# One-hot matrices of a routing table: pair index innermost, operands 16 bits wide

### What is the reference?

```python
normed = _rmsnorm(x, norm_weight)
logits = jnp.einsum('bsd,ed->bse', normed, router_weight)     # 8 experts
probs = jax.nn.softmax(logits, axis=-1)
topk_w, topk_idx = jax.lax.top_k(probs, TOP_K)                # 2 experts for each token
topk_w = topk_w / jnp.sum(topk_w, axis=-1, keepdims=True)
combine = jnp.sum(jax.nn.one_hot(topk_idx, E, dtype=normed.dtype) * topk_w[..., None], axis=-2)
for e in range(E):                                            # hidden width 352
    gu = jnp.einsum('bsd,hd->bsh', normed, gate_up_weight[e])
    gate, up = (gu[..., :HID], gu[..., HID:])
    out_e = jnp.einsum('bsh,dh->bsd', _silu(gate) * up, down_weight[e])
    moe_out = moe_out + combine[..., e, None] * out_e
```

### What does the change do?

The pair index j becomes the innermost dimension of both one-hots, so that the 32 pairs of a column lie beside each other. Two constant tables, `slot_rows` (128 columns x 32 pairs) and `tile_rows` (40 x 32), hold each column's number once for each pair; ACT writes them at the start of the program from `iota`, 4096 and 1280 elements in each partition, ahead of the transfer of the zero row. `of_tile` and `in_tile` become 16-bit floats. As `of_tile` is now the place minus the rest, it is 128 times the tile's number, and `tile_rows` is scaled in the same way; `places` has one DVE instruction more. PE reads `slot_one` and `tile_one` of a pair with a step of 32 elements (64 bytes). DVE waits once for the tables.

```diff
+ROWS16_COLS = (P + TABLE_COLS) * TILES * TOPK
...
-        slot_one = room[:, 1, :, :].bitcast(FP16).rearrange("p a (b s) -> p (a b) s", s=P)
-        tile_one = sb("tile_one", [P, TILES * TOPK, TABLE_COLS], FP16)
+        slot_one = room[:, 1, :, :].bitcast(FP16).rearrange("p t d -> p (t d)").rearrange("p (s j) -> p s j", j=TILES * TOPK)
+        tile_one = sb("tile_one", [P, TABLE_COLS, TILES * TOPK], FP16)
...
-        place, in_tile, of_tile = (sb(n, [P, TILES * TOPK], I32) for n in ("place", "in_tile", "of_tile"))
+        place, rest = (sb(n, [P, TILES * TOPK], I32) for n in ("place", "rest"))
+        in_tile, of_tile = (sb(n, [P, TILES * TOPK], FP16) for n in ("in_tile", "of_tile"))
...
                 for j in range(TILES * TOPK):
                     if j % n == 0:
                         pe.wait_ge(one_done, nth(QUARTERS, m, j // n))
-                    mm = pe.matmul(table_ps, slot_one[:, j, :], tile_one[:, j, :], start=j == 0, stop=j == TILES * TOPK - 1)
+                    mm = pe.matmul(table_ps, slot_one[:, :, j], tile_one[:, :, j], start=j == 0, stop=j == TILES * TOPK - 1)
                 mm.then_inc(table_done, 1)
...
                 act.wait_ge(load.small_in, 64)
+                act.activation(S.slot_rows, S.iota.unsqueeze(2).to_broadcast([P, P, TILES * TOPK]), ACT.Copy)
+                act.activation(S.tile_rows, S.iota[:, 0:TABLE_COLS].unsqueeze(2).to_broadcast([P, TABLE_COLS, TILES * TOPK]), ACT.Copy,
+                               scale=float(P)).then_inc(S.rows_done, 1)
                 act.wait_ge(load.zeros, 4)
                 act.dma_start(S.rows_in[TOKENS:TOKENS + 1, :], S.zero_row[0:1, :]).then_inc(S.zero_in, 16)
...
-                ch = Chain(dve, place_order, 9, m)
+                ch = Chain(dve, place_order, 10, m)
...
                 ch.link(dve.reduce_max(place[:, :], at_one[:, :, :, :].rearrange("p t k e -> p (t k) e"), axis=AX.X))
-                ch.link(dve.tensor_scalar(of_tile[:, :], place[:, :], 7, None, ALU.arith_shift_right))
-                ch.link(dve.tensor_scalar(in_tile[:, :], place[:, :], P - 1, None, ALU.bitwise_and))
-                ch.end()
+                ch.link(dve.tensor_scalar(rest[:, :], place[:, :], P - 1, None, ALU.bitwise_and))
+                dve.tensor_tensor(of_tile[:, :], place[:, :], rest[:, :], ALU.subtract).then_inc(place_order, 1)
+                dve.tensor_copy(in_tile[:, :], rest[:, :]).then_inc(place_order, 1)
+                dve.wait_ge(place_order, 10 * (m + 1))
...
+                dve.wait_ge(S.rows_done, 1)
                 ch = Chain(dve, index_order, 6, m)
-                ch.link(dve.tensor_tensor(tile_one[:, :, :], S.iota[:, 0:TABLE_COLS].unsqueeze(1).to_broadcast([P, n, TABLE_COLS]),
-                                          of_tile[:, :].unsqueeze(2).to_broadcast([P, n, TABLE_COLS]), ALU.is_equal))
+                ch.link(dve.tensor_tensor(tile_one[:, :, :], S.tile_rows, of_tile[:, :].unsqueeze(1).to_broadcast([P, TABLE_COLS, n]),
+                                          ALU.is_equal))
                 ch.link(dve.tensor_tensor(tile_one[:, :, :], tile_one[:, :, :],
-                                          S.code.unsqueeze(2).to_broadcast([P, n, TABLE_COLS]), ALU.mult))
+                                          S.code.unsqueeze(1).to_broadcast([P, TABLE_COLS, n]), ALU.mult))
                 for q in range(QUARTERS):
                     js = slice(q * cols, (q + 1) * cols)
-                    dve.tensor_tensor(slot_one[:, js, :], S.iota.unsqueeze(1).to_broadcast([P, cols, P]),
-                                      in_tile[:, js].unsqueeze(2).to_broadcast([P, cols, P]), ALU.is_equal).then_inc(one_done, 1)
+                    dve.tensor_tensor(slot_one[:, :, js], S.slot_rows[:, :, js],
+                                      in_tile[:, js].unsqueeze(1).to_broadcast([P, P, cols]), ALU.is_equal).then_inc(one_done, 1)
...
+        S.rows16 = sb("rows16", [P, ROWS16_COLS], FP16)
+        S.slot_rows = S.rows16[:, 0:P * TILES * TOPK].rearrange("p (s j) -> p s j", j=TILES * TOPK)
+        S.tile_rows = S.rows16[:, P * TILES * TOPK:].rearrange("p (i j) -> p i j", j=TILES * TOPK)
...
+        S.rows_done = ctx.enter_context(nc.semaphore("rows_done"))
```

### Where does the old version spend its time?

One profiled execution on the slowest core, in us unless ns is written; L12 is line 12 of the kernel. 1 busy time (PEld: TensorE's weight loads), 2 busy tenths in 40 slices (PEclk: granted clock), 3 DMA queues, 4 the chain that ended last, 5 costly groups with the idle time before them and its releaser, 6 DMA issues. The chain is left out here.

```text
span 667.2 us, 13443 instructions
## 1 busy us (share of the span) xinstructions
PE 480.6 (72%) x3826; PEld 427.1 (64%) x3826; DVE 468.4 (70%) x1306; ACT 310.0 (46%) x637; POOL 315.0 (47%) x387
## 2 busy tenths in 40 slices
PE   0711899898148999999996623998894186988476
PEld 0701788887047888888884623998893064877354
DVE  5695586666557999999995573776563756899545
ACT  3530654444346777777763401554342252544132
POOL 5776577775142222232222506677763141677440
PEclk9999999999558999999998555999897587989868
DMA  5242221121400000000000101111123200000002
GB/s 194 64 151 98 75 52 53 52 53 36 134 1 2 2 1 0 0 0 1 3 2 17 47 1 39 44 52 53 53 49 87 63 0 0 1 0 1 0 0 64
DMA packets 24790, 25.84 MB, mean 39 GB/s; under 512 B 3585, under 2 KB 20738, under 8 KB 24738
## 3 DMA queue, kind: packets, MB, share of 16 engines
q1 hardware_dynamic: 14944, 12.61, 6.3%
q0 software_dynamic: 4992, 10.23, 5.5%
q10 hardware_dynamic: 4802, 2.34, 1.2%
HBM read 16.91 MB, written 8.26 MB: 38 GB/s over the span
## 5 line engine op out<-in xcount | busy, mean ns | idle before, releaser
L884 POOL DMA_INDIRECT moe_slots<-rows_in,moe_source x78 | 77.0, 987 | 48.6 <-DVE moe_source L761 25.5
L890 POOL DMA_INDIRECT rows_out<-moe_slots,moe_target x78 | 76.8, 985 | 42.1 <-DVE moe_slots L800 28.4
L923 PE MATMUL psum<-whi,moe_x_hi 128*128 (+1 forms) x188 | 69.8, 371 | 9.9 <-issue 6.4
L1296 DVE TENSOR_REDUCE attn_block_max<-psum 128x3 f32<-128x384 f32 x128 | 67.7, 549 | 3.0 <-PE psum L1070 2.6
L564 PE MATMUL psum<-dn,moe_h_hi 128*128 (+1 forms) x234 | 65.2, 347 | 3.5 <-DVE moe_slots L800 3.5
L791 DVE TENSOR_TENSOR moe_hid<-psum,moe_silu 128x352 f32<-128x352 f32 x78 | 40.8, 523 | 35.4 <-PE psum L925 31.8
L925 PE MATMUL psum<-whi,moe_x_lo 128*128 (+1 forms) x188 | 63.4, 337 | 0.0
L924 PE MATMUL psum<-wlo,moe_x_hi 128*128 (+1 forms) x188 | 63.4, 337 | 0.0
L1425 POOL CAST attn_k_head<-attn_k_st 32x256 fp32r<-32x256 f32 x64 | 25.9, 404 | 77.1 <-DVE attn_k_st L1290 50.9
L632 ACT ACTIVATE moe_silu<-psum 128x352 f32<-128x352 f32 x78 | 36.3, 465 | 54.3 <-PE psum L925 54.1
L795 DVE TENSOR_TENSOR moe_h_lo<-psum,moe_h_hi 128x384 fp32r<-128x384 f32 x78 | 43.4, 557 | 17.5 <-ACT moe_h_hi L637 16.9
(11 more groups left out here) (259 smaller groups left out, 1453.4 us busy)
## 6 DMA issues: line engine op xcount, KB each, us to landing
stage<-in_weights SPq DMA_DIRECT2D x8, 544.0 KB, 4.3
moe_room<-rows_out SPq DMA_DIRECT2D x16, 256.0 KB, 4.7
rows_in<-moe_room ACTq DMA_DIRECT2D x7, 256.0 KB, 2.3
moe_slots<-rows_in,moe_source POOLq DMA_INDIRECT x78, 2.5
rows_out<-moe_slots,moe_target POOLq DMA_INDIRECT x78, 2.3
x<-in_x SPq DMA_DIRECT2D x4, 256.0 KB, 4.8
out_x<-x SPq DMA_DIRECT2D x4, 256.0 KB, 2.3
stage<-in_weights SPq DMA_DIRECT2D x2, 352.0 KB, 3.5
```

The source lines that it names most:

```text
L884: pool.indirect_dma_start(slots[:, j, :], None, S.rows_in, bass.IndirectOffsetOnAxis(ap=source[:, j:j + 1].bitcast(mybir.dt.uint32), axis=0))\
L890: pool.indirect_dma_start(S.rows_out, bass.IndirectOffsetOnAxis(ap=target[:, j:j + 1].bitcast(mybir.dt.uint32), axis=0), slots[:, j, :], N ...
L923: pe.matmul(out, whi, hi, start=True, stop=False)
L1296: dve.reduce_max(block_max[:, 2 * u + s, :], score_ps[:, s, :].rearrange("p (k q) -> p k q", q=P), axis=AX.X, negate=True).then_inc(N["max ...
```

### What were the times without the change?

| | us |
|---|---|
| median of three executions | 668.42 |
| the profiled execution | 669.06 |
| its span, first to last instruction | 667.2 |
| DVE busy in the span | 468.4 |
| PE busy in the span | 480.6 |
| one-hots on DVE, first MoE (43.24 to 55.22) | 11.98 |
| one-hots on DVE, second MoE (393.19 to 400.88) | 7.69 |

### What was predicted before the run?

DVE, busy nearly throughout around both tables, was taken as the bound there. First MoE -3.48 + 0.10 + 1.5 = -1.88 us, second -3.48 + 0.10 = -3.38, together -5.26: median 663.2 us, range 661.6 to 667.3.

### What happened to the run time?

The kernel now needs 0.88% less time.

The changed kernel takes 661.74 us, the median of four executions (661.09, 661.11, 662.37, 663.39); the kernel before took 667.87 us in the same runs (667.17 to 668.44). The ratio is 0.9912 with a 95% interval of 0.9889 to 0.9936: 4.3 to 7.4 us faster. The predicted 663.2 us lies 1.5 us above the median, and the range 661.6 to 667.3 us holds it, 0.1 us inside its lower end.

The account below looks back on a forecast made before the run.

Parts of the forecast that it names:

- The six operations on DVE: Two `tile_one` operations and four `slot_one` quarters in each MoE: 16-bit packed operands save 3.48 us per MoE.
- Rival 1: DVE's one-hots do not go faster: 670.1 us, or 667.4 us if only the quarters fail; chance 9%.
- One more small operation: `places` on DVE ends with three operations instead of two: 0.10 us more in each MoE.
- The turns with POOL: First MoE, POOL's weight subtractions alternating with DVE's one-hots: DVE's 4.37 us of waiting stay (bounds 3.0 and 4.7).
- ACT's tables: Program start, once: writing both tables delays the first chunk's scaling and so the first MoE's table by 1.5 us.
- PE's step of 64 bytes: PE's 32 load and product pairs per table: no cost taken, since a pair under 88 ns still fits.
- Rival 2: PE partly becomes the bound at the tables, 88 to 210 ns a pair: 663.2 to 668.4 us; chance 12%.
- Rival 3: PE becomes the bound at the tables, slower than before, from 211 ns a pair: 671.7 us at 263 ns; chance 6%.
- rival 4: First MoE gains nothing, ACT or the turns with POOL costing 1.9 us more: 665.1 us, up to 667; chance 8%.

Follow-up runs that it names:

- e3: The changed kernel with `of_tile` and `in_tile` as 32-bit floats: 668.92 us, ratio 1.0002 to the kernel before.
- e2: The kernel before, with ACT writing both tables and DVE waiting for them, but nobody reading them: 669.2 us, ratio 1.002.
- e4: The changed kernel again, unaltered, as a control in one batch: 663.43 us, ratio 0.9929 to the kernel before.
- e7: The changed kernel with DVE's four small operations on the owners moved behind the reader of the table: 663.22 us, ratio 0.9917 to the kernel before.
- e11: The changed kernel again, unaltered, as a control in another batch: 663.69 us, ratio 0.9909 to the kernel before.
- e1: The changed kernel with `slot_rows` holding 8 pairs instead of 32, read by all four quarters: 661.02 us, ratio 0.9903 to the kernel before.
- e9: The changed kernel with both one-hots in sets of two pairs (PE steps 4 bytes), ACT's tables 256 and 80 elements: 661.16 us, ratio 0.9882 to the kernel before.
- e6: The changed kernel with only `tile_one` in 16 sets of two pairs, so PE reads it at a step of 4 bytes: 663.28 us, one execution.
- e5: The changed kernel with only `slot_one` in 16 sets of two pairs, so PE reads it at a step of 4 bytes: 662.16 us, one execution.

### Why was the prediction right, step by step?

- **The six operations on DVE.** Right: 0.82 us and 0.60 us a quarter were forecast, 0.82 to 0.83 and 0.60 measured, 3.46 of 3.48 us a MoE. The middle price, one 32-bit word in the time of one element, was the right one of a span from 0 to 6.7 us. Rival 1 is what e3 shows when its cause is put in: with one wide operand 668.92 us and no gain.
- **One more small operation.** Right: from route to the first one-hot it was 393.19 - 385.20 = 7.99 us in the second MoE and is 390.33 - 382.24 = 8.09 us, the 0.10 us of the sum.
- **The turns with POOL.** Right: 4.44 us of waiting stay. Over both, the first MoE gives -3.26 us from route to gather where -3.38 was due.
- **ACT's tables.** Right in kind; the size stays open. 1.5 us was taken, 0.53 measured in the profile. The tables' own time was exact, and the zero row's issue, up to 0.49 us, runs beside them. The scaling starts 4.68 us after the constants have landed (6.55 to 11.23), and that landing varies: the 7.14 of the kernel before was one draw. In the six profiles with both full tables (after, e2, e3, e4, e7, e11) it lies between 6.55 and 7.70 and the first route between 32.06 and 33.38, 32.59 in the mean; in the other seven, the kernel before among them, ACT idles ahead of the scaling and the route lies between 31.31 and 32.07, 31.63 in the mean. By the routes the term is 1.0 us. The whole times put it higher, none of them sharply: 1.4 us in e2 (0.4 to 2.3), and between full and small tables in one batch 2.4 us (e4 and e1) and 2.5 us (e11 and e9, where the products are shorter too). With 1.0 the sum is -3.26 - 3.37 + 1.0 = -5.6 us, with 1.5 it is -5.1; the interval around the measured -6.13 holds both.
- **PE's step of 64 bytes.** No cost in time, as taken, but not for the reason given: here the prediction was lucky. "The nearest row is that of these very instructions" pointed to 36 ns; 84 to 87 ns came ((0.88 - 0.27) / 7 in the first MoE's groups of eight), just under the 88 ns worked out as the point where PE becomes the bound. The rule of the Trainium skill that was cited against the change (Advanced Engine Details and Errata, section "SBUF Cachelines") had the direction right: a pair costs 2.3 times as much. Rival 2's mechanism is there, less than 0.1 us short of binding; in e7 it binds once DVE has become 0.07 us quicker. A margin of a factor of 2.4 was claimed, and one of 1.05 (88 / 84) was left. The range had room for it; the chance of 12% was too low for a term so close.
- **Rival 3** (263 ns) and **rival 4** (first MoE gains nothing) are refuted by the pair's 84 ns and the first gather's -2.73 us.

### What carries over to other kernels?

For a two-tensor operation on DVE look at the width and the innermost step of all three operands, not of the output alone: e3's comparisons gain nothing with one 32-bit input, the multiplication of the kernel before gained nothing from three 16-bit operands while one was read with a step of zero, and e9's operations have the full rate with one operand in runs of only two 16-bit elements. A layout that suits one engine changes the step for the engine that reads it next; small sets serve both, and make the helper tables small as well. When a term "costs nothing because there is room", write down the limit (here 88 ns) and give the chance that the unseen cost lies beyond it, rather than trust the row that looks most alike.

### What was not expected of the hardware?

The load and the product both lengthen with the step, by groups of the trace (mean ns of one over both MoEs). Before:

```profile
L529 PE MATMUL psum<-moe_tile_one,moe_room 128*128 128x40 f16 x64 | 3.6, 203 | 24.1 <-DVE moe_room L752 24.1
L529 PEld LDWEIGHTS psum<-moe_tile_one,moe_room 128*128 128x128 f16 x64 | 2.7, 112 | 24.9 <-DVE moe_room L752 24.9
```

In the changed kernel:

```profile
L531 PE MATMUL psum<-moe_tile_one,moe_room 128*128 128x40 f16 x64 | 6.2, 270 | 15.9 <-DVE moe_room L759 15.9
L531 PEld LDWEIGHTS psum<-moe_tile_one,moe_room 128*128 128x128 f16 x64 | 5.5, 155 | 16.4 <-DVE moe_room L759 16.4
```

And with both operands at a step of 4 bytes (e9):

```profile
L533 PE MATMUL psum<-moe_tile_one,moe_room 128*128 128x40 f16 x64 | 3.6, 204 | 17.3 <-DVE moe_room L762 17.2
L533 PEld LDWEIGHTS psum<-moe_tile_one,moe_room 128*128 128x128 f16 x64 | 2.7, 112 | 18.2 <-DVE moe_room L762 18.2
```

A step of 4 bytes costs nothing against packed columns, one of 64 bytes 43 ns on the load and 67 ns on the product. Steps between were not tried. With the long step on the weights alone (e6) the load takes 163 ns and the product 232; on the moving operand alone (e5) 121 and 246. The pair takes much the same at both granted levels, 1.00 (2.4 GHz) in the first MoE and 0.50 (1.2 GHz) in the second: 87 and 84 ns. And a transfer issued by ACT's queue behind two operations was issued while the first of them still ran (6.56 beside 6.55 to 10.17).
